# An evenly spaced lookup plan, and attention outputs scaled by ScalarE and added by GpSimd instead of VectorE

### What is the reference?

```python
def _L0_attn_ref(x, Wq, Wk, Wv, Wo, bo, gamma, beta):
    ...
    scores = jnp.einsum('bqhk,bshk->hbqs', q, k) / np.sqrt(K).astype(np.float32)
    scores = jnp.where(scores == 0, jnp.float32(-1000000000.0), scores)
    att = jax.nn.softmax(scores, axis=-1)
    o = jnp.einsum('hbqs,bshd->bqhd', att, v).reshape(b, s, H * D)
    o = o @ Wo + bo
    y = o + x
    ...

def _L0_ffn_ref(x, W_q, keys, down_embed, up_embed):
    ...
    sim = jnp.einsum('pbnhd,hkpd->pbnhk', q, keys)
    sx, ix = jax.lax.top_k(sim[0], TOPK)
    sy, iy = jax.lax.top_k(sim[1], TOPK)
    all_scores = (sx[..., :, None] + sy[..., None, :]).reshape(b, n, HEADS, TOPK * TOPK)
    scores, pk_idx = jax.lax.top_k(all_scores, TOPK)
    ...
    h = jax.nn.softmax(scores, axis=-1) * h
    return jnp.einsum('bnhk,bnhkd->bnd', h, w_up)
```

### Which lines change?

The lookup starts two slots earlier and each of its steps gets a place from a table that repeats every 18 slots (three tiles, six similarity jobs), at the head of a slot ahead of the mask. GpSimd has a table of its own, and builds the candidates in two parts. In image 0's heads VectorE only forms the reciprocals, three slots earlier; ScalarE copies the three output tiles of a chunk out of PSUM, each scaled by its reciprocals, into a new two-deep buffer `value_sb`, and GpSimd adds that to `xn`. TensorE's next job on the bank waits for ScalarE's copy. The layer norms of the own image behind slot 78 take six slots instead of nine, and the stream's loops run over 156 slots instead of 154.

```diff
-LOOK_SLOT = UNITS + 20
+LOOK_SLOT = UNITS + 18
+LAST_SLOTS = 12
...
+SIM_SLOTS = (0, 3, 5)
+LOOK_PERIOD = 18
+LOOK_STEPS = ((1, 1, 2, 4, 4, 5, 7, 8, 8, 9, 12, 17),
+              (6, 6, 7, 10, 10, 11, 14, 16, 17, 18, 21, 25),
+              (13, 13, 14, 15, 15, 16, 20, 21, 21, 23, 27, 29))
+POOL_STEPS = ((5, 6, 10, 14), (11, 12, 19, 22), (16, 17, 25, 27))
+EXP_SLOTS = (7, 13, 18)
...
 def sim_slot(n):
 
-    return LOOK_SLOT + NT * (n // 3) + 2 * (n % 3)
+    return LOOK_SLOT + NT * (n // 3) + SIM_SLOTS[n % 3]
+
+def tile_start(t):
+
+    return LOOK_SLOT + LOOK_PERIOD * (t // 3)
 
 def look_steps(slot):
 
-    found = []
-    for t in range(NT):
-        a, b = sim_slot(2 * t), sim_slot(2 * t + 1)
-        after = sim_slot(2 * t + 3) + 4 if t + 1 < NT else b + 9
-        at = [a + 1, a + 1, a + 2, b + 1, b + 1, b + 2, b + 3, b + 3, b + 4, b + 4, b + 6, after]
-        found += [(t, step) for step, where in enumerate(at) if where == slot]
-    return found
+    return [(t, step) for step in range(12) for t in range(NT) if tile_start(t) + LOOK_STEPS[t % 3][step] == slot]
+
+def pool_steps(slot):
+
+    return [(t, step) for step in (3, 2, 0, 1) for t in range(NT) if tile_start(t) + POOL_STEPS[t % 3][step] == slot]
...
+            def add_values(c):
+
+                pool.wait_ge(values_copied, c - CHUNKS + 1)
+                tiles = slice(3 * c % NT, 3 * c % NT + 3)
+                nc.gpsimd.tensor_tensor(xn[:, tiles, :], xn[:, tiles, :], value_sb[:, c % 2, :, :],
+                                        ALU.add).then_inc(values_added, 1)
+
+            def stream():
+
+                for s in range(STREAM + LAST_SLOTS + LOOK_PERIOD):
+                    c = (s - 9) // 3
+                    if (s - 9) % 3 == 0 and CHUNKS <= c < ALL_CHUNKS:
+                        add_values(c)
+                    for t, step in pool_steps(s):
+                        if step < 2:
+                            candidates(t, (step,))
+                        elif step == 2:
+                            weigh(t)
+                        else:
+                            normalise_weights(t)
...
+                def values_out(c):
+
+                    at = 3 * c % UNITS
+                    act.wait_ge(over_sums_ready, c - CHUNKS + 1)
+                    act.wait_ge(oproj_done, c + 1)
+                    if c >= CHUNKS + 2:
+                        act.wait_ge(values_added, c - CHUNKS - 1)
+                    for j in range(3):
+                        last = nc.scalar.activation(value_sb[:, c % 2, j, :], ps[0:T, 7 * BANK + j * D:7 * BANK + (j + 1) * D],
+                                                    ACT.Copy, scale=rrec[:, at + j:at + j + 1])
+                    last.then_inc(values_copied, 1)
...
                     c = (s - 9) // 3
-                    if (s - 9) % 3 == 0 and 0 <= c < ALL_CHUNKS:
+                    early = (s - 6) // 3
+                    if (s - 6) % 3 == 0 and CHUNKS <= early < ALL_CHUNKS:
+                        at = 3 * early % UNITS
+                        dve.wait_ge(prob_ready, 3 * early + 3)
+                        nc.vector.reciprocal(rrec[:, at:at + 3], rowsum[:, at:at + 3]).then_inc(over_sums_ready, 1)
+                    if (s - 9) % 3 == 0 and 0 <= c < CHUNKS:
                         at = 3 * c % UNITS
                         link(nc.vector.reciprocal(rrec[:, at:at + 3], rowsum[:, at:at + 3]))
                         dve.wait_ge(oproj_done, c + 1)
-                        sum_ = y if c < CHUNKS else xn
                         for j in range(3):
                             t = (3 * c + j) % NT
                             last = nc.vector.scalar_tensor_tensor(
-                                sum_[:, t, :], ps[0:T, 7 * BANK + j * D:7 * BANK + (j + 1) * D],
-                                rrec[:, at + j:at + j + 1], sum_[:, t, :], ALU.mult, ALU.add)
+                                y[:, t, :], ps[0:T, 7 * BANK + j * D:7 * BANK + (j + 1) * D],
+                                rrec[:, at + j:at + j + 1], y[:, t, :], ALU.mult, ALU.add)
                         last.then_inc(y_added, 1)
+                    for t, step in look_steps(s):
+                        look_step(t, step)
...
                     beside_stream(s)
-                    for t, step in look_steps(s):
-                        look_step(t, step)
...
-            dve.wait_ge(y_added, ALL_CHUNKS)
+            dve.wait_ge(values_added, CHUNKS)
...
-                        if JOBS[before][2] == "o":
+                        if JOBS[before][2] == "o" and JOBS[before][4] >= CHUNKS:
+                            pe_.wait_ge(values_copied, JOBS[before][4] - CHUNKS + 1)
+                        elif JOBS[before][2] == "o":
                             pe_.wait_ge(y_added, JOBS[before][4] + 1)
```

More of the change, by code:

```diff
@@ L70 @@
 WHOLE_HEADS = range(H0, IMAGES * H0)
+SIM_SLOTS = (0, 3, 5)
[5 more added lines that the diff above has]
+EXP_SLOTS = (7, 13, 18)
 def sim_slot(n):
-    return LOOK_SLOT + NT * (n // 3) + 2 * (n % 3)
+    return LOOK_SLOT + NT * (n // 3) + SIM_SLOTS[n % 3]
+def tile_start(t):
+    return LOOK_SLOT + LOOK_PERIOD * (t // 3)
 def look_steps(slot):
-    found = []
-    for t in range(NT):
-        a, b = sim_slot(2 * t), sim_slot(2 * t + 1)
-        after = sim_slot(2 * t + 3) + 4 if t + 1 < NT else b + 9
-        at = [a + 1, a + 1, a + 2, b + 1, b + 1, b + 2, b + 3, b + 3, b + 4, b + 4, b + 6, after]
-        found += [(t, step) for step, where in enumerate(at) if where == slot]
-    return found
+    return [(t, step) for step in range(12) for t in range(NT) if tile_start(t) + LOOK_STEPS[t % 3][step] == slot]
+def pool_steps(slot):
+    return [(t, step) for step in (3, 2, 0, 1) for t in range(NT) if tile_start(t) + POOL_STEPS[t % 3][step] == slot]
 def look_exps(slot):
-    return [t for t in range(NT) if slot == sim_slot(2 * t + 1) + 4]
+    return [t for t in range(NT) if tile_start(t) + EXP_SLOTS[t % 3] == slot]
 def lookahead_jobs():
     jobs = [(-1, 0, "p", 0, c) for c in range(NC)] + [(-1, 0, "m", 0, c) for c in range(4)]
-    for s in range(STREAM + 10):
+    for s in range(STREAM + LAST_SLOTS):
         head, r = s // NT, s % NT
@@ L327, in vit_kernel @@
         v_whole, _ = place("v_whole", at_v, [T, 2, NT, D])
+        value_sb, _ = place("value_sb", o, [T, 2, 3, D])
         v_rest, o = place("v_rest", o, [T, 2, NT, D], FR)
@@ L413, in vit_kernel @@
         y_added = signal("y_added")
+        over_sums_ready = signal("over_sums_ready")
+        values_copied = signal("values_copied")
+        values_added = signal("values_added")
         sim_ps = signal("sim_ps")
@@ L610, in link, with candidates @@
                 pool.wait_ge(pool_seq, done[0])
-            def candidates(n):
-                pool.wait_ge(top_ready, 2 * n + 2)
+            def candidates(n, parts=(0, 1)):
                 sums, logits = cand[:, n % 2, :, :], prob_of(n)
                 sx, sy = top[:, n % 2, 0, :, :], top[:, n % 2, 1, :, :]
+                if 0 in parts:
+                    pool.wait_ge(top_ready, 2 * n + 2)
                 for i in range(SINGLES):
[L618 to L629, removed]
+                    if (0 if i < 4 else 1) in parts:
+                        w = RUN[i]
+                        nc.gpsimd.tensor_tensor(sums[:, :, START[i]:START[i] + w],
+                                                sx[:, :, i:i + 1].broadcast_to([T, NE_HEADS, w]),
+                                                sy[:, :, 0:w], ALU.add)
+                if 1 in parts:
+                    w = TOPK - SINGLES
+                    nc.gpsimd.tensor_tensor(sums[:, :, START[SINGLES]:NCAND], sx[:, :, SINGLES:TOPK],
+                                            sy[:, :, 0:1].broadcast_to([T, NE_HEADS, w]),
+                                            ALU.add).then_inc(cand_ready, 1)
+                    pool.wait_ge(cand_ready, n + 1)
+                    nc.gpsimd.tensor_tensor(logits, sums, sums[:, :, 0:1].broadcast_to([T, NE_HEADS, NCAND]),
+                                            ALU.subtract).then_inc(logit_ready, 1)
             def weigh(n):
@@ L672, in second_lookup @@
                         nc.gpsimd.memset(q_odd[head_rows[0], :, :].bitcast(FP32), 0.0).then_inc(pads_zero, 1)
-            first_lookup()
+            stream()
             pool.wait_ge(wexp_ready, 1)
@@ L745, in high_part @@
                     if kind == "o":
+                        if c >= CHUNKS:
+                            values_out(c)
                         return
@@ L1019, in beside_stream @@
                     stats_of(y)
+                    rstd(POST_EPS)
                 elif s == UNITS + 8:
-                    rstd(POST_EPS)
-                elif s == UNITS + 9:
                     link(normalise(y, y))
-                elif s == UNITS + 10:
                     dve.wait_ge(late_loaded, NLATE[0])
                     link(nc.vector.tensor_tensor(y[:], y[:], over_tiles(gamma_t), ALU.mult))
+                elif s == UNITS + 9:
```

(6 more changed lines are left out.)

### What did one profiled run look like?

How to read it: one execution, slowest core, us unless ns; L and a number is a source line. 1 busy time by engine, 2 the same in 40 slices (tenths; PEclk the granted TensorE clock), 3 DMA queues, 4 the chain that set the end, 5 groups by cost and what they waited for, 6 DMA issues and landing times.

```text
span 1166.7 us, 17222 instructions; the slowest of 8 cores (1159.0 to 1166.7 us)
## 1 busy us (share of the span) xinstructions
PE 945.7 (81%) x5532; PEld 739.7 (63%) x5532; DVE 931.5 (80%) x3602; ACT 672.3 (58%) x988; POOL 139.2 (12%) x259
## 2 busy tenths in 40 slices
PE   3689999999999989989889978556654458799996
PEld 2578999999889877667667755423433334555554
DVE  1389999889787967889889988879999578877751
ACT  1388888888789877767667764132222131444443
POOL 0000000000000001022223123023654000000000
PEclk9899999999999999989889999577777567888887
DMA  4222012220222012022020200100000000000000
GB/s 111 66 55 55 19 37 55 55 48 8 55 55 55 15 41 55 1 55 53 4 55 1 55 1 1 23 6 1 1 1 0 1 0 1 1 1 1 1 7 13
DMA packets 27127, 31.21 MB, mean 27 GB/s; under 512 B 15555, under 2 KB 20766, under 8 KB 27038
## 3 DMA queue, kind: packets, MB, share of 16 engines
q1 hardware_dynamic: 25734, 29.01, 11.6%
q10 hardware_dynamic: 1304, 1.11, 0.4%
HBM read 4.36 MB, written 0.52 MB: 4 GB/s over the span
## 4 chain that ended last, share of the span: by engine, by line
PE 45%; DVE 39%; ACT 5%; issue 5%; POOL 2%; SPq 1%; DMA 1%; POOLq 0%; DVEq 0%; ACTq 0%
PE ps L1442 36%; PE ps L1648 6%; DVE stage L1169 4%; DVE rings L1083 4%; DVE top L1150 3%; DVE best L1167 3%; DVE rings L1080 3%; DVE sims L1147 2%; DVE stage L1370 2%; DVE sims L1126 2%; DVE pt_rest L1097 2%; POOL stage L619 2%; ACT pt_high L695 1%; DVE top L1122 1%; ACT rings L695 1%
## 5 line engine op out<-in xcount | busy, mean ns | idle before, releaser
L1083 DVE CUSTOM_DVE_ANT_0 rings<-rings 114x1025 f32<-114x1025 f32 x144 | 177.5, 1232 | 5.0
L695 ACT ACTIVATE rings<-ps 114x1026 f32<-114x1026 f32 (+1 forms) x146 | 150.0, 1028 | 44.3 <-PE ps L1481 22.4
L793 ACT ACTIVATE rings<-rings,rowmax 114x1025 f32<-114x1025 f32 x144 | 165.1, 1146 | 10.8 <-DVE rowmax L1083 10.8
L1648 PE MATMUL ps<-ident,rings 114*114 114x114 f32 x1296 | 151.7, 263 | 10.6 <-DVE pt_rest L1097 5.5
L1648 PEld LDWEIGHTS ps<-ident,rings 114*114 114x114 f32 x1296 | 135.7, 135 | 33.8 <-issue 25.8
L1442 PE MATMUL ps<-pt_whole,v_whole 114*128 114x342 f32 x432 | 140.6, 463 | 0.0
L890 ACT ACTIVATE big<-ps 114x684 f32<-114x684 f32 (+1 forms) x108 | 75.5, 739 | 102.2 <-PE ps L1442 101.0
L1370 DVE TENSOR_REDUCE stage<-ps 114x1 f32<-114x342 f32 (+1 forms) x216 | 99.1, 508 | 35.5 <-PE ps L1442 35.4
L1080 DVE TENSOR_SCALAR rings<-rings 114x1025 f32<-114x1025 f32 x144 | 101.9, 708 | 31.5 <-ACT rings L695 30.5
L619 POOL TENSOR_TENSOR stage<-top 114x16 f32<-114x16 f32 (+5 forms) x144 | 41.0, 322 | 640.5 <-DVE top L1130 567.1
L1442 PE MATMUL ps<-k_both,q_high 128*114 128x342 f32 x432 | 112.2, 369 | 6.4 <-DMA q_rest<-kq_rest 6.4
(11 more groups left out here) (261 smaller groups left out, 1726.4 us busy)
## 6 DMA issues: line engine op xcount, KB each, us to landing
q_high<-kq_high SPq DMA_DIRECT2D x32, 256.5 KB, 4.9
q_rest<-kq_rest SPq DMA_DIRECT2D x32, 256.5 KB, 4.9
k_both<-kq_high SPq DMA_DIRECT2D x16, 256.5 KB, 3.0
k_both<-kq_rest SPq DMA_DIRECT2D x16, 256.5 KB, 4.0
base<-in_position_table SPq DMA_DIRECT2D x1, 513.0 KB
w_vo<-in_L_attn_Wv ACTq DMA_DIRECT2D x1, 512.0 KB
w_o<-in_L_attn_Wo ACTq DMA_DIRECT2D x1, 512.0 KB
routes<-in_L_ffn_W_q SPq DMA_DIRECT2D x2, 256.0 KB
```

The source lines that it names most:

```text
L695: return nc.scalar.activation(dst, src, ACT.Copy)
L793: nc.scalar.activation(mring[:, u % 3, 0:SEQ], mring[:, u % 3, 0:SEQ], ACT.Exp, bias=rowmax[:, u % UNITS:u % UNITS + 1], scale=-1.0, accum ...
L1083: nc.vector.tensor_tensor_reduce(out=mring[:, s % 3, 0:SEQ], in0=ring[:, s % 3, 0:SEQ], in1=mring[:, s % 3, 0:SEQ], scale=-1.0 / math.sqrt ...
L1648: last = nc.tensor.transpose(ps[0:T, at:at + T], mring[:, u % 3, T * kt:T * (kt + 1)], ident[0:T, 0:T])
```

### How long did it take before?

| | us |
|---|---|
| time, median of 3 runs (lowest to highest) | 1195.61 (1167.44 to 1222.45) |
| profiled execution, its own time | 1168.54 |
| span of its slowest core | 1166.7 |
| VectorE busy in the span | 931.5 (80%) |
| ScalarE busy | 672.3 (58%) |
| GpSimd busy | 139.2 (12%) |
| TensorE busy | 945.7 (81%) |

### What was expected?

It took alternating TensorE and VectorE waits to bound the 98 us period, with TensorE's 86.8 us as floor; 16.5 us gained over three periods less about 2.5 us lost gave minus 14 from 1168.5: 1154 us, range 1130 to 1178.

### Did it help?

The kernel now needs 1.7% less time.

The changed kernel took 1148.46 us (median of 4 runs, lowest 1147.03); the kernel before 1181.53 us (median of 4, lowest 1167.21). The ratio is 0.9834, with an interval of 0.9804 to 0.9865: 1.7% faster, near 20 us. Some executions are disturbed and take up to 5% longer, here two of the four before and one of the four after; the ratios leave them out, and so the ratio is not that of the two medians. The profiled execution took 1147.03 us (1168.54 before).

What follows compares the result with a forecast made beforehand.

Steps and rivals of the forecast that it cites:

- TensorE and VectorE wait for each other in turn, and no engine is full: Image 0's heads beside the first lookup: of 98 us, TensorE is busy 86.8, VectorE 85.0, ScalarE 68.0; waits alternate.
- The bank is what is given back, and the even plan gives nothing: In a 98 us period TensorE loses 8.6 us to the bank VectorE holds; the plan spreads lookup pieces, removes none.
- 5.2 us a period off VectorE's work: Image 0's accumulations leave VectorE: 0.87 us for each group of three, six groups a period.
- A floor of 86.8 us: In the lookup's 18 slots, the period cannot fall below TensorE's busy time, 11 us under the 98 us period.
- Half of the 11 us back: In the lookup periods, half the gap above TensorE's floor returns: 5.5 us a period, 16.5 us over three.
- The start: Ahead of the first lookup step: no loss in the sum; compressed normalisation blocking VectorE appears only in the slower case.
- The end, about 2.5 us lost: At the stream's end, the last weighting on GpSimd stands behind the last addition, losing about 2.5 us.
- The sum, 14 us: Whole kernel: 16.5 us gained and about 2.5 us lost, minus 14 us from the profiled 1168.5 us.
- ScalarE's three copies near 0.9 us: In image 0's heads, three 128-column copies take near 0.9 us, since one 384-column eviction took 0.49 us.
- The rival: ScalarE waits for TensorE's output, delaying exponentials 1 us in each of 24 chunks: 1190 us; any slower result got 0.07.
- GpSimd about 1.2 us a chunk, off the path: In image 0's heads, GpSimd's additions to xn take about 1.2 us a chunk and delay nothing on the path.

### Why the prediction came near in its sum and missed the main cause

The prediction was 1154 us, 14 us under the profiled execution before, with a range of 1130 to 1178; the kernel took 1148.5 us, 1.7% less by the ratio. The main cause of the outcome is the even plan for the lookup: VectorE's steps stand spread over the slots and no longer in heaps. With the even plan alone, its steps at the end of their slots as before and VectorE still taking image 0's outputs, the kernel took 1149.3 us, a ratio of 0.985 against 0.983 for the whole change. The same old heaps moved to the head of their slots left it at 0.997. The plan also starts the lookup two slots earlier, shortens the run of layer norms and gives GpSimd a table; none of these was run by itself, but in a period of 18 slots, where VectorE does the same work, VectorE had waited for GpSimd for only 2.1 us, and the even plan gained 9.6.

- **TensorE and VectorE wait for each other in turn, and no engine is full: right.** In 18 slots VectorE was not busy for 13 of 98 us. The whole change brought that to 4.7 of 85.6 us, and the even plan at the end of the slots to 2.9 of 88.3.
- **The bank is what is given back, and the even plan gives nothing: this is the step that failed.** The prediction put the gain on ScalarE taking the outputs out of PSUM, and said of the plan only that it "removes none" of the lookup's work. The even plan alone, with VectorE still reading the bank, brought the period from 97.9 to 88.5 us; the copies alone, in the old plan, brought it to 92.4. And in the even plan, with ScalarE freeing the bank but VectorE doing the additions, the kernel took 1155.4 us, just as without the copies (1155.6). A plan that moves work and removes none can be worth the waits that its heaps make: three waits of TensorE of up to 4.5 us became six of at most 2.1 us with the steps at the end of the slots, and two with 1.3 us in all with them at the head.
- **The copies have a part of the gain, and it is smaller in the period.** The prediction counted 5.2 us a period off VectorE's work, but its sum went by TensorE's busy time. With the even plan at the head of the slots, adding both the copies and GpSimd's additions took the kernel from 1155.6 to 1148.5 us, and VectorE from 85.5 busy us of 88.5 to 80.9 of 85.6. But the head of the slots costs 6 us against the end (1155.6 against 1149.3), ahead of the full periods and behind the last mask. So over the whole kernel the copies and the new place nearly cancel. Whether the copies would gain with the steps at the end of the slots was not tried.
- **A floor of 86.8 us, TensorE's busy time in a period: wrong.** The changed kernel's period of 85.6 us is shorter than that, with the same matmuls, and TensorE is busy for 80.2 us of it. The busy time held the slow clock: 86.7 us at a granted clock of 0.93 and 80.2 us at 1.00 are both 80 us at full clock, and so are the other kernels' (79.7 to 80.5). Of the 12.3 us that the period lost, 6.5 are TensorE's busy time and 5.8 its idle time; that is a division and not a cause, for with only the last addition of GpSimd moved, TensorE was busy for 81.9 us at 0.98 and the period was still 86.1. The Trainium skill ("Trainium Kernel Development and Optimization", section "Performance Expectations") warns that matmul busy time is a bad metric of how close a kernel is to roofline, since matmuls are pipelined. The trace agrees that it misleads, here by the granted clock that it holds.
- **Half of the 11 us back, 5.5 us a period over three periods, 16.5 us: right in direction, mis-sized.** The two full periods from slot 104 on gave 12.2 and 10.6 us (97.8 to 85.6, and 93.7 to 83.2), and slots 92 to 143 together 34.6 us.
- **The start: missed.** At slot 84, ahead of the first lookup step, the changed kernel is 3.3 us late in the profile, which the prediction had at nothing; six slots of layer norm in place of nine were in the prediction only as a danger in its rival. At slot 92, with the lookup two slots early, it is 7.1 us late; with the old plan and the copies it was not (438.9 against 441.1 us).
- **The end, about 2.5 us lost: right in direction, half the size.** From the last mask to the multiplication of `wexp` it takes 21.2 us where it took 16.2. GpSimd waits for the last outputs before it weighs the last tile; with the last addition moved behind that weighing, `wexp` is multiplied 3.4 us earlier, and the kernel took 1144.5 us. The even plan without any addition on GpSimd took 20.3 us there, so the plan has a loss of its own at the end, whose wait was not followed up.
- **The sum, 14 us, against some 20 us measured: near in part by luck.** A gain of 34.6 us was set at 16.5, and the 7.1 us lost ahead of the lookup at nothing; two misses of opposite sign brought the sum near.
- **ScalarE's three copies near 0.9 us: right.** They took 0.88 to 0.91 us. The rival, in which they hold up the exponentials in every chunk and give 1190 us (24 chunks of 1 us on 1168.5 would be 1192.5), did not come: in all 24 chunks ScalarE waited 1.4 us for TensorE ahead of them.
- **GpSimd about 1.2 us a chunk, off the path: right on the mean (1.20 us, single additions 0.99 to 2.01), not quite for the path:** the last addition lies on it, and additions beside VectorE's mask slow both, as the last part shows.

### What carries over to other kernels?

Where two engines take turns and neither is full, look first at how the side work on them is heaped: an even plan for VectorE's steps, with no work removed, gave here (0.985) what it gave together with ScalarE's copies and GpSimd's additions (0.983). Never take TensorE's busy time of a stretch as a floor without multiplying it by the granted clock of that stretch: here a wait of 3.2 us was followed by matmuls that took 6.8 us at the low clock and 3.7 us at the high one. And what each part of a change gives was found here only by running each part alone, and each place alone.

### What did the runs show of the hardware?

GpSimd's and VectorE's operations stretch each other. In the changed kernel's timeline, GpSimd's and VectorE's operations at 516 to 523 us:

```profile
518.95 1.59 POOL L672 TENSOR_TENSOR xn<-xn,value_sb 114x384 f32<-114x384 f32 x1 [3.78 <-ACT value_sb L782]
520.51 2.18 POOL L657 TENSOR_SCALAR stage<-stage 114x400 f32<-114x400 f32 x1
```
```profile
516.33 1.23 DVE L1132 CUSTOM_DVE_ANT_0 rings<-rings 114x1025 f32<-114x1025 f32 x1
...
519.71 1.91 DVE L1132 CUSTOM_DVE_ANT_0 rings<-rings 114x1025 f32<-114x1025 f32 x1
```

The mask's second operation reads two SBUF tiles and takes 1.23 us alone and 1.91 us beside GpSimd; GpSimd's addition takes 1.59 us there and 0.99 us alone, its scalar operation 2.18 and 1.21. GpSimd's spans are rough in this profile. The Trainium skill ("GPSIMD Engine Reference", section "1. Specifications") says that GpSimd's SBUF interfaces are shared with VectorE and contend with VectorE instructions of two SBUF inputs; the trace agrees, both sides get slower. In a period it is small: the operation's mean rose from 1228 to 1335 ns over 18, 1.9 us. It is not the additions alone: the even plan without them had 1327 ns with VectorE's steps at the head of the slots and 1248 ns with them at the end, under the same table for GpSimd. So it comes as much from which of GpSimd's lookup operations run beside the mask.
